# A transformer block with ternary feed-forward weights: sliced weight loads, earlier sums, and a regrouped last step

## What was changed

- `wkT` and `wqT` are loaded in four slices each, in turn, with a semaphore for each slice; `x` of block 1 is loaded before `wvT` instead of after the keys of block 1.
- The greatest bias magnitude and the scale from it (`bias_max`, `bias_scale`) are computed in the opening. The sum of the magnitudes (`small_sums`, `small_values`) comes at the end of step 6 instead of in step 7.
- There are four `wneg` buffers instead of two, the new ones in the place of `wm`; GpSimd makes four `neg` slices ahead of the probabilities of block 5.
- In step 7 `xattn_o` comes before `att_o` and writes to another PSUM bank; VectorE takes `x1_sum` and `x1_norm` of block 7 before `x2_sum` of block 5, and `z_turn` of block 5 moves behind `k_rows` of block 7.
- For the last two blocks the sum with the skewed scores (`radd`) and the product with the row factors (`probs_scale`) run on VectorE.
- For the first eight hidden slices the high part `gh` is made by ScalarE.

```diff
+        for i in range(2):
+            wneg.append(wm[i].bitcast(F16).rearrange("p (w n) -> p w n", w=2))
...
-            sp.dma_start(wkT[:, :, 0:DC], A["wkT"]).then_inc(s["wk_loaded"], 16)
             sp.dma_start(rows_gb.rearrange("p a b -> p (a b)"), A["rows_gb"].partition_broadcast(P)).then_inc(s["rows_loaded"], 16)
-            sp.dma_start(vec, A["vec"]).then_inc(s["vec_loaded"], 16)
-            sp.dma_start(wqT, A["wqT"]).then_inc(s["wq_loaded"], 16)
+            for e in range(KE):
+                sp.dma_start(wkT[:, e, 0:DC], A["wkT"][:, e, :]).then_inc(wk_loaded[e], 16)
+                if e == 0:
+                    sp.dma_start(vec, A["vec"]).then_inc(s["vec_loaded"], 16)
+                sp.dma_start(wqT[:, e, :], A["wqT"][:, e, :]).then_inc(wq_loaded[e], 16)
             load_x(0)
...
             load_kt(0, 2)
+            load_x(1)
             sp.dma_start(wvT, A["wvT"]).then_inc(s["wvo_loaded"], 16)
...
-            load_x(1)
             sp.dma_start(relT, A["relT"]).then_inc(s["rel_loaded"], 16)
...
+                if not more:
+                    for f in range(4):
+                        neg(f)
                 if r is not None:
                     probs_scale(r)
                 if more:
                     x_bias(p + 1)
-                else:
-                    for f in range(3):
-                        neg(f)
-                if r is not None:
-                    row_rstd(r, "ln2_var", "ln2_rstd", VE2, RS2)
-                    add_fb2(r)
+                    if r is not None:
+                        row_rstd(r, "ln2_var", "ln2_rstd", VE2, RS2)
+                        add_fb2(r)
                 if more:
                     rstd(p + 1, 0)
                     key_offsets(p + 1)
-                    rstd(p + 1, 1)
+                    if n:
+                        rstd(p + 1, 1)
                 else:
-                    neg(3)
                     neg(4)
                 row_rstd(p, "ln1_var", "ln1_rstd", VE1, RS1)
+                if n == 0:
+                    rstd(p + 1, 1)
                 add_abo(p)
-                if t is not None:
+                if t is not None and t < LAST_T - 1:
                     radd(t)
...
             for n in range(NT):
                 step(n)
+            row_rstd(LAST_T - 2, "ln2_var", "ln2_rstd", VE2, RS2)
             neg(5)
-            neg(6)
-            probs_scale(LAST_T - 1)
-            neg(7)
+            add_fb2(LAST_T - 2)
+            for f in range(6, 8):
+                neg(f)
             row_rstd(LAST_T - 1, "ln2_var", "ln2_rstd", VE2, RS2)
             add_fb2(LAST_T - 1)
-            radd(LAST_T)
-            for f in range(AHEAD, AHEAD + EXP_AFTER + 1):
-                neg(f)
-            probs_scale(LAST_T)
-            for f in range(AHEAD + EXP_AFTER + 1, KF):
+            for f in range(8, KF):
                 neg(f)
...
+                if i < HIGH_ON_ACT:
+                    act.wait_ge(s["gelu_done"], i + 1)
...
+                    act.activation(gh[i % 3], gf[i % 2], ACT.Identity, bias=0.0, scale=sm(FS)).then_inc(s["gelu_high"], 1)
...
-            pe.wait_ge(s["wq_loaded"], 16)
+            pe.wait_ge(s["ident_ready"], 1)
+            pe.wait_ge(s["b1_step"], 1)
+            pe.transpose(U[0:1, 0:P], sm(BMAX), ident_f).then_inc(s["b1_ps"], 1)
             for e in range(KE):
+                pe.wait_ge(wq_loaded[e], 16)
                 pe.wait_ge(s["k_ready"], e + 1)
...
-            pe.matmul(S[2][:, P:P + NW], ones_f, sm(WSUM, NW), start=True, stop=True)
...
+                pe.wait_ge(s["xattn_taken"], LAST_T)
+                pe.matmul(W[0][:, 0:NW], ones_f, sm(WSUM, NW), start=True, stop=True).then_inc(s["small_ps"], 1)
...
                 turn_context(p)
                 if more:
                     x_turn(p + 1)
+                if not more:
+                    xattn_o(p)
                 if r is not None:
                     att_o(r)
...
                     scores(p + 1, ORDER[0])
-                xattn_o(p)
-                if r is not None:
-                    z_turn(r)
+                    xattn_o(p)
+                    if r is not None:
+                        z_turn(r)
...
                 y_turn(p)
+                if n == LAST_T - 1:
+                    small_sums()
...
             k_rows(LAST_T)
+            z_turn(LAST_T - 2)
             relative(LAST_T)
...
+                if t >= LAST_T - 1:
+                    dve.wait_ge(s["clip_done"], t + 1)
+                    dve.wait_ge(s["skew_loaded"], 32 * (t + 1))
+                    dve.tensor_tensor(ssb, ssb, rsk, ALU.add).then_inc(s["radd_done"], 1)
...
+                if t >= LAST_T - 1:
+                    dve.wait_ge(s["row_scale_step"], 5 * (t + 1))
+                    dve.tensor_tensor(psb, psb, rows16[:, 4, :].unsqueeze(2).to_broadcast([P, H, L]), ALU.mult).then_inc(s["probs_ready"], 1)
...
+                if not more:
+                    return
...
+            ternary(0)
+            clip(LAST_T - 1)
+            ternary(1)
+            x1_sum(LAST_T)
+            x1_norm(LAST_T)
+            x2_sum(LAST_T - 2)
+            ternary(2)
+            x2_norm(LAST_T - 2)
+            v_out(LAST_T - 1)
             row_shift(LAST_T - 1)
+            ternary(3)
+            row_scale(LAST_T - 1)
+            z_low(LAST_T - 2)
+            ternary(4)
+            clip(LAST_T)
             ternary(5)
-            row_scale(LAST_T - 1)
+            x2_sum(LAST_T - 1)
+            x2_norm(LAST_T - 1)
             ternary(6)
-            clip(LAST_T)
-            x2_sum(LAST_T - 1)
+            v_out(LAST_T)
             ternary(7)
-            x2_norm(LAST_T - 1)
-            v_out(LAST_T)
...
-                dve.wait_ge(s["gelu_done"], i + 1)
...
+                if i >= HIGH_ON_ACT:
+                    dve.wait_ge(s["gelu_done"], i + 1)
...
+                    dve.tensor_scalar(gh[i % 3], gf[i % 2], sm(FS), None, ALU.mult).then_inc(s["gelu_high"], 1)
```

More of the change, by code:

```diff
@@ L216, in build_program @@
                   "z_ready fb2_added z_turned z_high_ready z_low_ready").split()
-        names += ("wsum_done small_ps b1_step b1_max_step small_step wthr_ready neg_done ternary_done hidden_ps gelu_done gelu_high "
+        names += ("wsum_done small_ps b1_ps b1_step b1_max_step small_step wthr_ready neg_done ternary_done hidden_ps gelu_done gelu_high "
                   "gelu_low ffn_step ffn_out_ps out_ready").split()
         s = {n: sem(n) for n in names}
-        x_loaded = [sem(f"x_loaded{t}") for t in range(NT)]
+        x_loaded = [sem(f"x_loaded{i}") for i in range(2)]
         nat_loaded = [sem(f"nat_loaded{k}") for k in range(NG + 1)]
         kt_loaded = [sem(f"kt_loaded{i}") for i in range(2)]
+        wk_loaded = [sem(f"wk_loaded{e}") for e in range(KE)]
+        wq_loaded = [sem(f"wq_loaded{e}") for e in range(KE)]
         wm_loaded = [sem(f"wm_loaded{i}") for i in range(2)]
@@ L680, in step @@
                     spread_factors(p + 1, 1)
-                if r is not None:
+                if r is not None and more:
                     z_out(r)
@@ L698, in _ @@
             k_out(LAST_T)
+            z_out(LAST_T - 2)
             g_out(LAST_T)
@@ L718, in _ @@
                 act.activation(gf[i % 2], HID[i % 2][:, :], ACT.Gelu, bias=col("ffn_b1", i % KF), scale=1.0).then_inc(s["gelu_done"], 1)
+                if i < HIGH_ON_ACT:
+                    act.wait_ge(s["gelu_done"], i + 1)
+                    if i >= 3:
+                        h, f = (i - 3) // KF, (i - 3) % KF
+                        if f < KF - 1:
+                            act.wait_ge(s["ffn_step"], (KF - 1) * h + f + 1)
+                        else:
+                            act.wait_ge(s["ffn_out_ps"], 4 * (h + 1))
+                    act.activation(gh[i % 3], gf[i % 2], ACT.Identity, bias=0.0, scale=sm(FS)).then_inc(s["gelu_high"], 1)
         @block.tensor
         def _(pe):
-            pe.wait_ge(s["wq_loaded"], 16)
+            pe.wait_ge(s["ident_ready"], 1)
+            pe.wait_ge(s["b1_step"], 1)
+            pe.transpose(U[0:1, 0:P], sm(BMAX), ident_f).then_inc(s["b1_ps"], 1)
             for e in range(KE):
+                pe.wait_ge(wq_loaded[e], 16)
                 pe.wait_ge(s["k_ready"], e + 1)
@@ L728, in _, with bias_max @@
                         ins.then_inc(s["wqk_ps"], 1)
+            def bias_max():
+                pe.wait_ge(s["b1_max_step"], 2)
+                pe.matmul(U[:, P:P + 2], ones_f[0:1, :], small[0:1, BMX:BMX + 2], start=True, stop=True).then_inc(s["b1_ps"], 1)
             def x_turn(t):
@@ L758, in key_factors @@
                         at_least(pe, s["xattn_taken"], p)
+                        if p == LAST_T:
+                            pe.wait_ge(s["small_step"], 6)
                     if g == 1:
@@ L817, in k_rows @@
                 else:
-                    pe.wait_ge(s["xattn_taken"], NT)
+                    pe.wait_ge(s["att_out_taken"], t - 1)
                 for m in range(KD):
```

(87 more changed lines are left out.)

45 lines of the change are left out of this document (12 added, 33 removed).

## The program it belongs to

```python
def reference(x, ctx_768, ...):
    x = x + xattn(layernorm(x), ctx_768)      # cross-attention: one head, 1601 keys
    x = x + attn(layernorm(x))                # self-attention: 16 heads of 32, relative positions
    x = x + ffn(layernorm(x))                 # 512 -> 2048 -> 512
    return x

def xattn(m1, m2):
    x1, x2 = layernorm(m1) * g1 + b1, layernorm(m2) * g2 + b2
    q, k, v = x1 @ Wq + bq, x2 @ Wk + bk, x2 @ Wv + bv
    return softmax(q @ k.T * 512 ** -0.5) @ v @ Wo + bo

def attn(x):                                  # per head
    s = clip(q @ k.T / sqrt(32), -1e5, 1e5) + q @ rel_emb[i - j + 511]
    a = softmax(s); a = a / (a.sum() + 1e-8)
    return (a @ v) @ Wo + bo

def ternary(w):
    scale = max(mean(abs(w)), 1e-8)
    return clip(round(w / scale), -1, 1)

def ffn(x):
    return gelu(x @ ternary(W1).T + b1) @ ternary(W2).T + b2
```

## Where the time went without the edit

| what | value |
|---|---|
| median of three runs | 589.73 us |
| lowest and highest | 583.04 and 590.18 us |
| the profiled execution: its time, its span | 585.43 us, 583.4 us |
| mean granted TensorE clock | 0.968 |
| TensorE matmuls busy | 531.3 us, 91% of the span |
| VectorE, ScalarE, GpSimd busy | 341.9, 190.7, 201.2 us |
| `neg` on GpSimd (L443) | 32 instructions, 1704 ns each |
| `ternary` on VectorE (L1366) | 32 instructions, 917 ns each |
| skewed scores to DRAM, and back: issue to landing, median | 8.7 us, 12.7 us |

### Its profile

The page is one execution under the profiler, slowest core; times in us unless marked ns, Lnnn a source line. Parts: engine busy times, 40 slices in busy tenths (PEclk is TensorE's granted clock), DMA queues, the critical chain, the costliest instruction groups (busy, mean ns, idle before and its releaser), DMA issues.

```text
span 583.4 us, 10422 instructions
## 1 busy us (share of the span) xinstructions
PE 531.3 (91%) x4171; PEld 305.5 (52%) x4171; DVE 341.9 (59%) x769; ACT 190.7 (33%) x447; POOL 201.2 (34%) x136
## 2 busy tenths in 40 slices
PE   2999888988999999999999999989578879999996
PEld 1754346544664754755755566474274324444442
DVE  4951393381785758568468378573564779535333
ACT  0243023432534623642542552351023231222110
POOL 0240431224307306225233530716584957100000
PEclk9999998998999999999999999989977989999999
DMA  8999964597598598699869859333415220001001
GB/s 304 420 391 389 416 247 159 223 326 297 180 369 267 201 400 218 261 331 273 308 247 271 326 192 324 129 151 108 124 70 145 80 70 32 2 0 73 0 1 72
DMA packets 41616, 122.45 MB, mean 210 GB/s; under 512 B 19544, under 2 KB 21336, under 8 KB 36704
## 3 DMA queue, kind: packets, MB, share of 16 engines
q1 hardware_dynamic: 23776, 109.20, 51.2%
q10 hardware_dynamic: 17792, 12.58, 9.1%
HBM read 111.29 MB, written 10.49 MB: 209 GB/s over the span
## 4 chain that ended last, share of the span: by engine, by line
PE 60%; DVE 11%; POOL 10%; issue 9%; DMA 6%; ACT 3%; SPq 0%; DVEq 0%; ACTq 0%; POOLq 0%
PE u_ps L889 12%; PE s_ps L1123 8%; PE w_ps L1108 7%; PE s_ps L799 7%; PE w_ps L912 5%; PE u_ps L810 5%; POOL area L443 4%; DMA area<-in_x_dram 3%; POOL area L408 2%; PE s_ps L726 2%; PE w_ps L749 2%; DVE area L1186 2%; DMA area<-in_kt_dram 2%; PE w_ps L877 2%; DMA area<-in_wqT_dram 1%
## 5 line engine op out<-in xcount | busy, mean ns | idle before, releaser
L1186 DVE BATCH_NORM_STATS2 area<-area 128x6 f32<-128x384 f32 (+1 forms) x208 | 99.5, 546 | 23.9 <-DMA area<-in_nat_dram 23.9
L889 PE MATMUL u_ps<-area 128*64 128x384 f32 (+1 forms) x416 | 73.4, 496 | 4.3 <-DVE area L1242 4.3
L799 PE MATMUL s_ps<-area 128*64 128x512 f32 (+1 forms) x384 | 71.9, 518 | 2.7 <-DMA area<-in_kt_dram 1.7
L1123 PE MATMUL s_ps<-area 128*128 128x512 f16 x256 | 61.8, 385 | 6.1 <-DVE area L1466 6.1
L1108 PE MATMUL w_ps<-area 128*128 128x512 f16 x256 | 60.7, 378 | 0.1
L443 POOL TENSOR_SCALAR area<-area 128x512 f16<-128x512 f32 x32 | 54.0, 1704 | 3.7 <-DVE area L1366 3.7
L1224 DVE CUSTOM_DVE_ANT_0 area<-w_ps,area 128x512 f32<-128x512 f32 x24 | 15.4, 689 | 64.3 <-PE w_ps L772 64.3
L408 POOL TENSOR_TENSOR area<-area 128x16 f32<-128x16 f32 (+1 forms) x16 | 39.0, 2442 | 39.7 <-DVE area L1201 39.7
L718 ACT ACTIVATE area<-w_ps,area 128x512 f32<-128x512 f32 x32 | 21.9, 688 | 84.8 <-PE w_ps L1108 79.3
L889 PEld LDWEIGHTS u_ps<-area 128*64 128x64 f32 (+1 forms) x416 | 27.9, 137 | 38.1 <-issue 30.5
L799 PEld LDWEIGHTS s_ps<-area 128*64 128x64 f32 x384 | 23.8, 140 | 42.3 <-issue 38.2
(11 more groups left out here) (167 smaller groups left out, 835.0 us busy)
## 6 DMA issues: line engine op xcount, KB each, us to landing
area<-in_nat_dram SPq DMA_DIRECT2D x48, 768.0 KB, 9.7
area<-in_kt_dram SPq DMA_DIRECT2D x24, 1536.0 KB, 8.0
area<-in_wf_dram SPq DMA_DIRECT2D x32, 256.0 KB, 8.5
skew<-area ACTq DMA_DIRECT2D x8, 1024.0 KB, 8.7
area<-in_wf_dram SPq DMA_DIRECT2D x16, 512.0 KB, 3.3
area<-in_aw_dram SPq DMA_DIRECT2D x4, 1024.0 KB, 9.1
area<-skew ACTq DMA_DIRECT2D x16, 256.0 KB, 12.7
area<-in_x_dram SPq DMA_DIRECT2D x8, 256.0 KB, 10.2
```

Source lines behind the costliest of these rows:

```text
L799: ins = pe.matmul(S[ch][u * L:(u + 1) * L, 0:n], a_sb[:, c, u * L:(u + 1) * L], x[:, u, c, :], start=(c == 0), stop=(c == KC - 1))
L889: ins = pe.matmul(U[u * L:(u + 1) * L, 0:DC], pT[g % 2][0:m, i, u * L:(u + 1) * L], nat[0:m, j, u, :], start=(j == 0), stop=(j == NJ - 1))
L1123: ins = pe.matmul(S[q], g[i % 3][:, q * P:(q + 1) * P], wf16[:, f, 1, :], start=(f == 0 and z == 0), stop=(f == KF - 1 and z == 1))
L1186: dve.bn_stats(st[b][0:m, 2 * j + u, :], nat[0:m, j, u, :]).then_inc(s["key_stats"], 1)
```

## On the chip

Run time went down by 3.6%.

| | before | changed |
|---|---|---|
| median | 587.88 us | 565.87 us |
| lowest and highest | 583.04 and 590.18 us | 564.58 and 566.35 us |
| span of the profiled execution | 583.4 us | 564.6 us |
| mean granted TensorE clock | 0.968 | 0.986 |
| TensorE busy | 531.3 us, 91% | 525.6 us, 93% |

The changed kernel takes 0.964 times the time of before, 95% interval 0.960 to 0.968. Between the medians it is 22 us less. The two profiled executions took 585.43 and 566.35 us, so the traces can place only 19 of these 22 us; the rest lies in the scatter of the executions.

The account below looks back on a forecast made before the run. The prediction took TensorE's waits, in the opening and mostly at the end of the pairs through GpSimd's chain, as the cost: 589.7 less 5 and 13 gives 572 us, range 562 to 583.

Parts of the forecast that it names:

- The opening: At the start and first blocks: 4 us from sliced weights, about 2 us from earlier x, part given back, 5 us in all.
- The earlier x of block 1: In the stretch from 45 to 60 us, where TensorE idles 3.1 us: loading x sooner gives about 2 us.
- keys as a wait that gives a part back: In the stretch from 45 to 60 us the DMA engines are full, so part of both opening gains returns as key waits.
- The 4 us for the earlier fold itself: At the start: with both weights in four slices, the first pair arrives after roughly half the 7.67 us wait, saving 4 us.
- The idle time of the last step: At the end of the pairs: 8 of 12.4 us idle before 440 us would go, and 3 of the 6.5 behind it.
- The clock: At the end of the pairs, where TensorE's clock falls to 0.74: a higher clock gives 2 us.
- The links through GpSimd: At the end of the pairs: skewed-score sum, then two weight slices, 7.24 us, before probabilities are scaled; the change gives links to VectorE.
- the two risks: Near the feed-forward part: VectorE's inherited passes and the last block's DRAM trip could keep that part from starting sooner.
- the last block's trip through DRAM: Before the third hidden slice: with TensorE earlier, this trip (8.7 and 12.7 us) may be waited for.
- VectorE's added work: At the end of the pairs: VectorE inherits four passes over 1024 elements, and is busy 16.7 of 20 us from 460 to 480.
- The time given for no gain beyond the opening: Whole kernel: if both risks keep the feed-forward part from starting sooner, only the opening's part is left, 584 us.

## Looking back

### Why the prediction held, and which of its terms did not

The main cause of the gain of 22 us is where the work stands in the fixed orders of TensorE, VectorE and GpSimd in the last step of the pipeline. In the kernel before, VectorE's sum of block 7 and GpSimd's sum of block 6's skewed scores both had their inputs by 415 us and were taken at 421.7 and 426.1 us, since both stood behind the slices of the ternary weights. TensorE waited 9.1 us for what follows the first and 2.4 us for what follows the second. From the q product of block 6, which opens that step, to the first hidden slice of the feed-forward part the time in the profiled executions fell from 75.6 to 57.2 us: 11.0 us of TensorE's idle time, and 7.4 us of its busy time for nearly the same matmuls, at a granted clock of 1.00 instead of 0.86. That is 18.4 of the 19 us between the two profiled executions.

No single edit carries it. Putting block 7's sum ahead of the slices, in the kernel before, changed nothing (1.000 of before, 0.996 to 1.003): the wait at block 7 fell to 3.1 us, the next one rose from 2.4 to 9.0 us. Putting the sum of block 6's skewed scores ahead as well gave 5.4 us (0.991 of before, 0.987 to 0.994), about a quarter of the whole. In the changed kernel, moving only block 7's output product back cost 6.7 us, moving only the sums of the magnitudes back 4.6 us. These amounts are not to be added up as exact shares, since the waits overlap. The early `neg` slices with their two more buffers, VectorE's order, and ScalarE's part in the first eight hidden slices were not undone by themselves, so their shares are not shown.

Point by point:

- The whole: 572 us, range 562 to 583, was forecast; 565.87 us was measured. The gain was forecast as 18 us and is 22 us between the medians. That the sum came so near is in part luck: it had 5 us for the opening, which gave nothing, and 13 us for the last step, which gave 18.4 in the traces.
- The opening, forecast at 5 us, gave nothing: with whole weights and the later load of x put back the changed kernel took 565.09 us. The step that failed is that TensorE's earlier start would last. It did start the weight fold at 7.54 instead of 10.35 us, but it then waited 2.99 us for the last keys of the first block, and the score matmuls around that wait took 10.16 instead of 8.31 us, with the clock at 0.62 behind it. The earlier x of block 1 did take the wait ahead of the first weighted sums from 3.4 to 0.35 us, but both kernels began these sums at 60.3 us. The kernel before came to these keys later and did not wait for them, and its key loads were shorter, 14.7 us from issue to landing in the median against 17.5. The prediction named keys as a wait that gives a part back; with the clock behind it, it gives all back.
- The 4 us for the earlier fold itself were 2.8 us. The prediction had VectorE's first slice of the key weights folded well before the query weights landed; it was folded at 9.90 us, 0.4 us before. In the changed kernel TensorE waited for this slice of VectorE's, 1.48 us, and not for the load.
- The idle time of the last step was forecast to fall by 8 us of 12.4 before 440 us, and by 3 more behind it. The mechanism was right and the sum of 11 us fits the 11.0 us found, but it was placed wrongly. From the q product of block 6 to the turn of block 6's probabilities the idle time fell from 14.0 to 2.5 us, and behind it nothing was gained: the feed-forward part takes 130.35 us after 130.65, although TensorE's waits for VectorE in the hidden slices fell from 6.1 to 4.8 us.
- The clock, forecast at 2 us, is the term that was mis-sized: 4.9 of the 7.4 us of busy time are three groups of matmuls that the low clock had stretched: the q product of block 7 with 5.71 and 3.84 us (granted clock 0.65 and 1.00), the output product of block 6's self-attention with 5.79 and 3.71 (0.63 and 1.00), the first weighted sums of step 7 with 3.75 and 2.80 (0.74 and 1.00). The Trainium skill, TensorE: Matmul & The Clock Gate, What's actually happening, says that a gate passes a share of the clock's pulses by how busy the array has been; the trace agrees at the first of these, where the low clock follows the 9.1 us wait. The second stood behind 0.74 us of idle time in both kernels, so the wait right before it does not explain its dip.
- The links through GpSimd were named as the chain. They were, but because of what stood ahead of them in GpSimd's order, not because of the engine: with the softmaxes of both last blocks back on GpSimd the changed kernel took 567.56 us, 1.7 us more, within the scatter of the runs. The chain also ran through VectorE, whose two waiting ternary slices held back block 7; the prediction counted on this being moved, but did not have it as the longer of the two waits.
- Of the two risks, the last block's trip through DRAM did not come: VectorE added the last skewed scores at 445.26 us without having waited for them. VectorE's added work cost nothing on balance, but it shows: VectorE was busy 25.9 of the 27.8 us behind the first hidden slice, and the two waits that are left there, 2.11 and 2.69 us, stand behind its softmax passes of block 7. With these passes on GpSimd the waits were 5.5 us.
- The time given for no gain beyond the opening, 584 us, is a slip: 589.7 less 5 is 584.7.

### What to carry to other kernels

Where engines with fixed orders meet, look for an instruction whose input has long been ready and which stands behind one whose input is not; the gap between the two on the timeline is the prize. Expect the wait to move to the next such place until every chain that arrives there has been moved, and try the moves together before you discard them one by one. A wait of TensorE can cost more than its length, since the matmuls behind it may run at the lower clock: behind the 9.1 us here, a product of 3.84 us took 5.71. An earlier start is worth only what the next load allows.

### What the runs showed of the hardware

The clock's dip needed no long wait. The same 32 matmuls of block 7's q product took 3.84 us at a granted clock of 1.00. Behind 2.76 us of idle time, with both sums moved ahead in the kernel before, they took 5.46 us at 0.69; behind 3.22 us, with block 7's output product moved back in the changed kernel, 6.63 us at 0.56. The dip also came without a reason that the profile shows: with only the opening undone the output product of block 6's self-attention took 5.40 us at 0.68, where the changed kernel's took 3.71 us at 1.00 behind the same 0.74 us wait. With the two weights loaded in eight slices instead of two, fewer bytes were moved at the start: 287 GB/s in the first 15 us, against 308 before and 307 with the opening undone.
